# A two-layer attention and expert kernel on eight cores: constants split by first use, loads reordered, keys made batch by batch, fillers and instruction order placed anew

## The edit

The constants are split over three tiles: `early` now carries the identity and the block mask with the key and query weights, `for_values` the value weights with the two tiles that the value spreading needs, and `consts` the rest, loaded late. The two DMA queues issue in another order. The key tiles are made in a step each, with one scalar_tensor_tensor in place of a product and a sum, and the scores of a batch wait for that batch's tile only. ScalarE runs one Exp on a constant at the start. A new filler step, beat, waits for a top-k step and then runs three filler matmuls. ORDER is a new list, with 86 fill steps (306 before) and 28 beats. Some pairs of semaphores are merged and their counts doubled.

```diff
-CONSTS = dict(ident=P, centre=P, blk=HG, spread=REP, ownheads=NCH * VB, before=P, prio=E, prec=PART * NT, notfirst=1,
-              heads=H, headrow=D, lastrow=P)
-EARLY = dict(wk0=D, wv0=D, wq0=D)
+EARLY = dict(ident=P, blk=HG, wk0=D, wq0=D)
+VALUE = dict(wv0=D, spread=REP, ownheads=NCH * VB)
+CONSTS = dict(centre=P, before=P, prio=E, prec=PART * NT, notfirst=1, heads=H, headrow=D, lastrow=P)
...
         def _(e):
+            e.dma_start(mask_u8[:], mask.broadcast_to([P, B * KEYS]).rearrange("p (b k) -> p b k", b=B)).then_inc(s["mask_in"], 16)
             e.dma_start(early[:], early_d).then_inc(s["early_in"], 16)
-            e.dma_start(cols[:], cols_d).then_inc(s["cols_in"], 16)
-            e.dma_start(mask_u8[:], mask.broadcast_to([P, B * KEYS]).rearrange("p (b k) -> p b k", b=B)).then_inc(s["mask_in"], 16)
-            e.dma_start(maskT_u8[:], maskT).then_inc(s["rows_in"], 16)
-            e.dma_start(rows[:], rows_d.broadcast_to([P, sum(ROWS.values())])).then_inc(s["rows_in"], 16)
-            for j in range(1, NJ):
+            e.dma_start(ctx_sb[:], ctxT).then_inc(s["ctx_in"], 16)
+            e.dma_start(maskT_u8[:], maskT).then_inc(s["maskT_in"], 16)
+            e.dma_start(xs[:, 1], x[:, 1]).then_inc(s["x1_in"], 16)
+            e.dma_start(weights[:], weights_d).then_inc(s["weights_in"], 16)
+            e.dma_start(rows[:], rows_d.broadcast_to([P, sum(ROWS.values())])).then_inc(s["weights_in"], 16)
+            for j in range(2, NJ):
                 e.dma_start(xs[:, j], x[:, j]).then_inc(s["x_rest"], 16)
-            e.dma_start(weights[:], weights_d).then_inc(s["weights_in"], 16)
+            e.dma_start(consts[:], consts_d).then_inc(s["consts_in"], 16)
...
             e.dma_start(xs[:, 0], x[:, 0]).then_inc(s["x_in"], 16)
-            e.dma_start(ctx_sb[:], ctxT).then_inc(s["ctx_in"], 16)
-            e.dma_start(consts[:], consts_d).then_inc(s["consts_in"], 16)
+            e.dma_start(cols[:], cols_d).then_inc(s["mask_in"], 16)
+            e.dma_start(for_values[:], value_d).then_inc(s["value_in"], 16)
+            e.wait_ge(s["ones_set"], 1)
+            e.activation(table_in[:], ones[:, 0:1], ACT.Exp)
...
-            def kblk(_):
+            def kstand(_):
                 e.wait_ge(s["k0_copied"], 1)
                 e.tensor_tensor(k0_first[:], k0[:], first[:], ALU.mult).then_inc(s["k_step"], 1)
+                e.tensor_tensor(k0_fill[:], k0[:], mask_f[:], ALU.mult).then_inc(s["k_step"], 1)
                 e.wait_ge(s["k_step"], 1)
                 e.tensor_reduce(k0_stand[:], k0_first[:], AX, ALU.add).then_inc(s["k_step"], 1)
-                e.tensor_tensor(k0[:], k0[:], mask_f[:], ALU.mult).then_inc(s["k_step"], 1)
-                e.wait_ge(s["k_step"], 2)
-                e.tensor_tensor(k0_fill[:], masked[:], k0_stand[:, :, None].broadcast_to([P, B, KEYS]), ALU.mult).then_inc(s["k_step"], 1)
-                e.wait_ge(s["k_step"], 4)
-                e.tensor_tensor(k0[:], k0[:], k0_fill[:], ALU.add).then_inc(s["k_step"], 1)
-                e.wait_ge(s["k_step"], 5)
-                e.wait_ge(s["consts_in"], 16)
-                for b in range(B):
-                    e.tensor_tensor(kblk0[:, b], ...)
+            def kblk(b):
+                hold(e, "k_step", 3)
+                e.scalar_tensor_tensor(k0[:, b], masked[:, b], k0_stand[:, b:b + 1], k0_fill[:, b], ALU.mult, ALU.add).then_inc(s["k0_kept"], 1)
+                hold(e, "early_in", 16)
+                e.wait_ge(s["k0_kept"], b + 1)
+                e.tensor_tensor(kblk0[:, b], ...)
...
             def scores(n):
-                    hold(e, "kblk0_made", B)
+                    hold(e, "kblk0_made", b + 1)
...
             def eturn(n):
-                    hold(e, "consts_in", 16)
...
+            def beat(k):
+                hold(e, "topk_step", 2 * k + 1)
+                bank_free(e, "T0", f"beat@{k}")
+                for _ in range(BEAT):
+                    mm(T0, warm_in[:], warm_in[:, None, :].broadcast_to([P, 4, P]), start=True, stop=True, skip_group_check=True)
...
+BEAT = 3
-ORDER = """fillT0@35 fillT0@19 fillT0@16 fillT0@8 hstats@0 k0m@0 hroot@0 fillT0@21 k0c@0 fillT0@27 fillT0@17 hshift@0 hnorm@0 masks@0 xbias@0 hturn@0
-fillT0@26 hT@0 vm@0 fillT0@4 fillT0@6 fillT0@1 fillT0@0 fillT0@22 vkeep@0 fillT0@24 fillT0@11 fillM0@30 fillT0@15 fillM0@29 fillT0@5 kblk@0
-fillT0@18 hq@0 fillT0@14 hqT@0 vs0@0 hstats@1 sa@0 vs1@0 vmask@0 hroot@1 mx@0 sb@0 mx@1 vs2@0 fillT0@9 hshift@1 fillT0@7 subA@0 hnorm@1
...
+ORDER = """hstats@0 masks@0 hroot@0 k0m@0 fillT0@0 k0c@0 fillT1@1 fillT1@2 fillT1@3 fillM0@4 fillM1@5 fillM1@6 fillM0@7 hshift@0 kstand@0 hnorm@0 vm@0
+vkeep@0 hturn@0 hstats@1 fillT0@8 hT@0 hq@0 kblk@0 hroot@1 fillT0@9 hqT@0 vs0@0 kblk@1 kblk@2 sa@0 sb@0 xbias@0 vmask@0 fillM1@10 mx@0 vs1@0
+mx@1 k1m@0 vs2@0 hshift@1 subA@0 hnorm@1 subB@0 sa@1 vmask@1 sb@1 exp@0 mx@2 fillT1@11 hturn@1 mx@3 k1c@0 ta@0 hT@1 vmask@2 subB@1 ca@0 tb@0
...
+oT@2 mb@0 mbc@0 zturn@3 yroot@2 lg@2 zTc@3 ynorm@2 fillM1@17 gate@2 qkva@12 qkvb@13 qs@12 qs@13 qkva@14 gown@1 qkvb@15 gexp@2 qs@14 qs@15
...
+fillT1@65 q1c@0 qSa@0 ustats@2 vroot@1 fillT1@66 keepS@0 qSb@0 z2s@1 uroot@2 tk@0 fillM1@67 beat@0 tk@1 less@0 beat@1 x2p@2 tk@2 lturn@1
+lT@1 keepS@1 ask@1 beat@2 tk@3 q1c@1 exp1@0 qSa@1 beat@3 x2s@2 tk@4 vroot@2 beat@4 tk@5 fillT1@68 beat@5 tk@6 beat@6 tk@7 beat@7 ge@0 less@1
...
```

More of the change, by code:

```diff
@@ L63, in parts, with build @@
     return out
-def build(nc, x, ctxT, ctx_own, mask, maskT, consts_d, early_d, weights_d, cols_d, rows_d, vblk1_d, b2_d, w1T_d, w2_d, out):
+def build(nc, x, ctxT, ctx_own, mask, maskT, consts_d, early_d, value_d, weights_d, cols_d, rows_d, vblk1_d, b2_d, w1T_d, w2_d, out):
     with ExitStack() as stack:
@@ L72, in build @@
         consts = sb("consts", [P, sum(CONSTS.values())])
-        C = parts(consts, CONSTS)
         early = sb("early", [P, sum(EARLY.values())])
+        for_values = sb("for_values", [P, sum(VALUE.values())])
         weights = sb("weights", [P, sum(WEIGHTS.values())])
-        Wt = parts(weights, WEIGHTS) | parts(early, EARLY)
+        C = parts(consts, CONSTS) | parts(early, EARLY) | parts(for_values, VALUE)
+        Wt = parts(weights, WEIGHTS) | parts(early, EARLY) | parts(for_values, VALUE)
         cols = sb("cols", [P, sum(COLS.values())])
@@ L696, in hstats @@
             def hstats(j):
-                if j == 0:
-                    e.wait_ge(s["x_in"], 16)
+                if j < 2:
+                    e.wait_ge(s[("x_in", "x1_in")[j]], 16)
                 else:
-                    hold(e, "x_rest", 16 * (NJ - 1))
+                    hold(e, "x_rest", 16 * (NJ - 2))
                 hold(e, "h_xn", B * j)
@@ L733, in nm @@
                 e.wait_ge(s["pv_made"], u + 1)
[L734 to L736 removed]
+                hold(e, "pv_norm", 2 * u)
+                e.reciprocal(rden[:], pv[:, :, HD]).then_inc(s["pv_norm"], 1)
+                e.wait_ge(s["pv_norm"], 2 * u + 1)
                 hold(e, "o_turned", j - 1)
@@ L999, in end @@
                 e.tensor_tensor(fin[:, t], x3[:, t], vv[:], ALU.add).then_inc(s["f_fin"], 1)
-            walk(e, dict(masks=masks, kblk=kblk, kblk1s=kblk1s, vkeep=vkeep, vmask=vmask, wmix=wmix, b12b=b12b, hstats=hstats, mx=mx, subA=subA, subB=subB, hshift=shift_("x"), zshift=shift_("z"),
+            walk(e, dict(masks=masks, kstand=kstand, kblk=kblk, kblk1s=kblk1s, vkeep=vkeep, vmask=vmask, wmix=wmix, b12b=b12b, hstats=hstats, mx=mx, subA=subA, subB=subB, hshift=shift_("x"), zshift=shift_("z"),
                          nm=nm, xadd=xadd, zstats=zstats, qs=qs, red=red, soft=soft, softw=softw, wv=wv, res=res, ystats=ystats, gate=gate,
@@ L1306, in fill @@
                 return f
-            walk(e, dict({f"fill{bank}": fill(bank) for bank in ("T0", "T1", "M0", "M1")}, k0m=k0m, vm=vm, k1m=k1m, vs0=spread(0), vs1=spread(1), vs2=spread(2), wgm=wgm, wm0=merged(0), wm1=merged(1),
+            walk(e, dict({f"fill{bank}": fill(bank) for bank in ("T0", "T1", "M0", "M1")}, beat=beat, k0m=k0m, vm=vm, k1m=k1m, vs0=spread(0), vs1=spread(1), vs2=spread(2), wgm=wgm, wm0=merged(0), wm1=merged(1),
                          wm2=merged(2), wu0=upright(0), wu1=upright(1), b12t=b12t, hturn=hturn, hq=hq_, sa=scores(0), sb=scores(1),
@@ L1337 @@
[L1337 to L1340, removed]
@@ new lines @@
+tb@2 tc@2 mx@9 cc@2 sa@5 cb@2 subB@4 ta@3 tb@3 mx@10 ca@3 v@2 exp@4 subA@5 hstats@3 cb@3 tc@3 nm@2 cc@3 sb@5 sa@6 hroot@3 mx@11 ta@4 xbias@1
+tb@4 mx@12 v@3 cb@4 subA@6 ca@4 xbias@2 subB@5 hqT@2 exp@5 nm@3 sb@6 sa@7 mx@13 tc@4 ot@0 cc@4 mx@14 aT@0 ta@5 subA@7 ca@5 op@0 subB@6 tb@5
+xadd@0 tc@5 cb@5 v@4 hshift@3 zstats@0 cc@5 exp@6 zroot@0 nm@4 sb@7 sa@8 zshift@0 mx@15 v@5 znorm@0 subB@7 mx@16 hnorm@3 zbias@0 zturn@0
+subA@8 ta@6 nm@5 zTc@0 sb@8 sa@9 kblk1s@0 exp@7 mx@17 qkva@0 tb@6 ca@6 qs@0 qkvb@1 subB@8 tc@6 qkva@2 qs@1 cc@6 cb@6 mx@18 sb@9 subA@9 ta@7
@@ new lines @@
```

(31 more changed lines are left out.)

131 lines of the change are left out of this document (48 added, 83 removed).

## What the kernel has to compute

```python
x = x + _L0_xattn_ref(_layernorm(x), ctx, ctx, mask, Wq, bq, Wk, bk, Wv, bv, Wo, bo)      # 16 heads of 8, 77 keys, masked softmax
x = x + _L0_ffn_ref(_layernorm(x), ...)    # attention over the 4 batches (4 heads of 32), LN, MoE (8 experts, top 1, capacity), LN
x = x + _L1_xattn_ref(_layernorm(x), ctx, ctx, Wq, Wk)                                     # 16 heads, top 32 of 77 keys, softmax
x = x + _L1_ffn_ref(_layernorm(x), W_r, W_k, W_v, mu_r, mu_k)                              # token shift, sigmoid(r) * (relu(k)^2 @ W_v)

# in _L0_xattn_ref
scores = jnp.einsum('bnlh,bnph->bnlp', qm, km) / np.sqrt(HEAD_DIM)
scores = jnp.where(mask[:, None, None, :], scores, -1e8)
out = jnp.einsum('bnlp,bnph->bnlh', jax.nn.softmax(scores, -1), vm)

# in _L1_xattn_ref
cutoff = jax.lax.top_k(scores, 32)[0][..., -1:]
w = jax.nn.softmax(jnp.where(scores >= cutoff, scores, -jnp.inf), axis=-1)
```

## Where the time went without the edit

| what | value |
|---|---|
| median of 3 runs | 249.98 us (248.93 to 265.98) |
| the profiled execution's own time | 248.29 us |
| its span on the profiled (slowest) core | 246.5 us |
| PE, DVE, ACT, POOL busy | 92%, 81%, 37%, 36% |
| chain that ended last, by engine | PE 44%, DVE 35%, issue 6%, DMA 5%, POOL 4%, ACT 4% |
| chain, filler matmuls (L1304) into psT | 9% |
| filler matmuls into psT, all | 286, 78.6 us |
| loads, by size: consts 609 KB, early 192 KB, ctx 154 KB, first x 256 KB | 11.5, 4.6, 6.2, 5.5 us from issue to landing |

### One profiled run, no edit

One profiled execution on the slowest core, in us unless ns is written; L12 is line 12 of the kernel. 1 busy time (PEld: TensorE's weight loads), 2 busy tenths in 40 slices (PEclk: granted clock), 3 DMA queues, 4 the chain that ended last, 5 costly groups with the idle time before them and its releaser, 6 DMA issues.

```text
span 246.5 us, 4215 instructions; the slowest of 8 cores (242.1 to 246.5 us)
## 1 busy us (share of the span) xinstructions
PE 227.1 (92%) x1402; PEld 152.8 (62%) x1402; DVE 200.8 (81%) x781; ACT 90.4 (37%) x199; POOL 88.5 (36%) x108
## 2 busy tenths in 40 slices
PE   8289999999999999999999889879999979998796
PEld 5055577888778868986988534345444434554673
DVE  0578989798999999998889789966799997799521
ACT  0501696656567754566324502110021203102211
POOL 0121010011291757177749765711260151102210
PEclk9959999999999999999999999999999995999759
DMA  6899700000000000000000000000000000000000
GB/s 108 205 336 345 259 8 0 4 0 3 0 3 1 0 3 0 0 3 1 4 1 0 3 0 0 0 1 3 0 0 1 3 1 0 0 0 1 3 0 21
DMA packets 2517, 8.15 MB, mean 33 GB/s; under 512 B 619, under 2 KB 1344, under 8 KB 2240
## 3 DMA queue, kind: packets, MB, share of 16 engines
q1 hardware_dynamic: 2064, 6.84, 9.1%
q10 hardware_dynamic: 432, 1.04, 1.7%
HBM read 7.75 MB, written 0.13 MB: 32 GB/s over the span
## 4 chain that ended last, share of the span: by engine, by line
PE 44%; DVE 35%; issue 6%; DMA 5%; POOL 4%; ACT 4%; ACTq 0%; DVEq 0%; POOLq 0%
PE psT L1304 9%; PE psM L1126 8%; DVE w1T L915 6%; DVE top L913 5%; PE psT L1114 5%; DMA consts<-in_consts 5%; PE psM L1154 3%; PE psS L1102 3%; DVE top L708 2%; DVE macc L840 2%; PE psT L1016 2%; PE psM L1251 2%; POOL prod L338 2%; DVE sc L764 2%; DVE vals L787 2%
## 5 line engine op out<-in xcount | busy, mean ns | idle before, releaser
L1304 PE MATMUL psT<-warm_in 128*128 128x512 bf16 x286 | 78.6, 399 | 1.2 <-ACT pT L569 1.2
L1304 PEld LDWEIGHTS psT<-warm_in 128*128 128x128 bf16 x286 | 29.0, 104 | 34.8 <-issue 10.2
L1126 PE MATMUL psM<-vblk,pT 128*128 128x81 f32 (+1 forms) x320 | 38.1, 273 | 0.0
L1126 PEld LDWEIGHTS psM<-vblk,pT 128*128 128x128 f32 (+1 forms) x320 | 37.0, 192 | 1.4 <-issue 0.9
L708 DVE TENSOR_REDUCE top<-psS 128x8 f32<-128x616 f32 x32 | 24.8, 792 | 3.4 <-PE psS L1102 3.3
L338 POOL TENSOR_TENSOR prod<-qkv 128x512 f32<-128x512 f32 x16 | 20.2, 1289 | 14.3 <-DVE qkv L757 12.8
L1114 PE MATMUL psT<-consts,e 128*128 128x128 f32 (+1 forms) x160 | 23.5, 276 | 0.8 <-ACT pT L492 0.5
L1114 PEld LDWEIGHTS psT<-consts,e 128*128 128x128 f32 (+1 forms) x160 | 18.2, 142 | 6.9 <-issue 3.9
L475 ACT ACTIVATE e<-s 128x1232 f32<-128x1232 f32 x16 | 19.6, 1228 | 4.7 <-DVE s L720 3.9
L346 POOL TENSOR_TENSOR pair<-vals 128x256 f32<-128x256 f32 x16 | 13.2, 823 | 14.5 <-DVE vals L787 14.5
L314 POOL TENSOR_TENSOR rstd_x<-veps_x,power 128x4 f32<-128x4 f32 x4 | 4.2, 1039 | 39.6 <-DVE veps_x L694 39.6
(11 more groups left out here) (253 smaller groups left out, 393.5 us busy)
## 6 DMA issues: line engine op xcount, KB each, us to landing
w1T<-in_w1T SPq DMA_DIRECT2D x1, 2064.0 KB
w<-in_w SPq DMA_DIRECT2D x1, 2048.0 KB
xs<-in_x SPq DMA_DIRECT2D x3, 256.0 KB, 10.1
weights<-in_weights SPq DMA_DIRECT2D x1, 644.0 KB, 10.7
consts<-in_consts ACTq DMA_DIRECT2D x1, 609.0 KB, 11.5
rows<-in_rows SPq DMA_DIRECT2D x1, 576.0 KB
xs<-in_x ACTq DMA_DIRECT2D x1, 256.0 KB, 5.5
early<-in_early SPq DMA_DIRECT2D x1, 192.0 KB, 4.6
```

Source lines behind the costliest of these rows:

```text
L1126: ins = mm(pv_thrice[:, :, at:at + VB], pT[0:CHUNK[c], u % 2, c], v[:, None, :].broadcast_to([CHUNK[c], 3, VB]), start=(c == 0), stop=(c = ...
L1304: mm(dict(T0=T0, T1=T1, M0=M0, M1=M1)[bank], warm_in[:], warm_in[:, None, :].broadcast_to([P, 4, P]), start=True, stop=True, skip_group_ch ...
```

## Expected

Bound in turn by loads, by VectorE and TensorE together, then by VectorE's top-k and then TensorE. 249.4 - 4 (head) - 2 (end), middle 0 +- 2, gave 243.4 us; expected 243.0, range 237.5 to 247.

## Measured

The kernel now needs 1.4% less time.

The changed kernel took 245.35 us (median of 4 runs, 243.97 to 246.51) beside 251.37 us for the kernel before on the same chips; the ratio is 0.9859, 95% interval 0.9809 to 0.9908. It is faster, by 1.4%. (The ratio is not that of the two medians: it leaves out runs in a slower state, into which each of these kernels falls now and then.) The profiled execution took 244.67 us.

A forecast was written before the change was run, and what follows sets the result against it.

The forecast's parts named there:

- The head: Up to the first scores: they start near 17 us, 5 earlier, less about 0.8 for two key tiles; net -4 us.
- The sum: Statistics to 7.8 us, masks 3.1, normalization 1.8, so the first block's transpose at about 12.7 and first scores near 17.
- The milestone: Start of the first scores, used to measure the early gain: near 17 us, where it was 22.21.
- The middle: Part bound by VectorE and TensorE together: the same work in a new order, 0 +- 2 us.
- The end: VectorE's top-k, then TensorE: fewer fillers, paced by the top-k, give back about 2 us; lower clock has little left to take.
- The way to the other side: Three fillers per top-k step leave TensorE's clock at 0.50 through top-k and following blocks: 3 us lost, time 248 us.

## Looking back

### Why the prediction was wrong, though its time was near

The main cause of the measured outcome: the new order behind the first top-k step, with three fillers tied to each top-k step, kept TensorE's clock at 1.00 through the last 12 us, where it had been 0.50. From the first top-k step to the last result it takes 56.8 us in place of 61.6 (medians of the eight cores), and 4.5 of these 4.8 us come behind the last comparison with the top-k cutoff, where the clock differs. With this tail alone, on the old kernel, the ratio was 0.972; with those fillers taken out of the changed kernel the clock was 0.50 from about 188 us to the end and the ratio 1.005; and in a run with the old tail the one core whose clock happened to stay at 1.00 took 11.6 us for the last part, the others about 16. The rest of the change lost 2.0 us of this.

Point by point:

- Forecast: 243.0 us, 2.6% less than 249.4 (its terms add up to 243.4; the last 0.4 has none), most likely faster by over 2%. Measured: 245.35 us, within the range, and a ratio of 0.986. The direction was right, the gain about half of what was said, and its place was wrong. That the time fell within the range is luck: the gain at the end, 2.8 us larger than forecast, made up for one of two misses of 3 us, in the head and in the middle.
- The head, "first scores near 17, net -4". This step failed. The scores started at 19.1 on the slowest core, and the maximum behind them, VectorE's first over scores, at 22.2 in place of 23.1 (median): 0.9 us. The sum took the transpose at 12.7, with normalization right behind the statistics; it started at 15.67. ScalarE takes its steps in list order, and the copy of the projected keys, which needs the context, stands ahead of the normalization; the context had been moved from second place on ScalarE's queue to third on SyncE's and landed at 10.9 in place of 7.4 us. Even so the normalized block was there at 14.48; the last 1.2 us came from TensorE's queue, where eight fillers and the value projection stood between the key projection and the transpose. By the Trainium skill, TensorE: Matmul & The Clock Gate, Architectural detail: the array is 16× 32×32, not 1× 128×128, ACT and DVE queues are strict FIFO; the trace agrees, with xn at 12.84 directly behind the copy at 12.42. The sum had followed the removed load and not the ones that moved back. On VectorE the late context came through as waits of 0.65 us for the copied keys and 1.39 us for the value projection, until 15.88 us (slowest core); from there it worked without a wait to the first maximum. The start of the sum was misread too: the scores of the kernel before, at 22.21 on its slowest core, were taken to wait for all four key tiles, which were done at 21.10. What came later were ScalarE's copy of the queries, done at 21.98, and TensorE's value spreading, ahead of the scores in its queue:

```profile
21.24 1.04 PE L1044 MATMUL psT<-vsrc,consts 77*128 77x108 f32 x8
21.29 0.69 ACT L469 ACTIVATE q0T<-psM,cols 128x512 f32<-128x512 f32 x1 [6.38 <-PE psM L1092]
```

Two more runs bear on the head: with the new loads and key code but the whole old order the kernel was not faster at all (1.000, first maximum 1.5 us later than before), and with the context load moved back to ScalarE's queue the first maximum stayed at 22.3, since the value constants then ended the wait.
- The milestone, the first scores, was wrong as well. The first score product is TensorE's; the engine that bounds this part is VectorE. Up to 36 us it had 24.3 us of work behind it before (core 2) and 23.7 us after (core 3): no lead.
- The middle, "same work in a new order, 0". Failed by 2.9 us: from the first maximum to the first top-k step it takes 156.2 to 156.3 us in every kernel that walks the whole old list there, whichever loads it has, and 158.8 to 159.8 us in every one that walks the new list without more fillers. That it is the list is shown by these. The loss is busy time of VectorE: 139.66 us between these marks on core 2 in place of 136.84 (idle for 19.4 in place of 19.1), and 137.21 with the new loads and key code in the old order. Of it, 0.8 us is the fourth key tile, put off from before the first maximum (so that of the head's 0.9 us hardly any was a gain), and most of the rest is operations of the same shape that ran longer: 16 products that weight values took 13.1 us in place of 11.7, and each of the five longest ran beside a GpSimd operation. No run moved them away from GpSimd's, so that this is the reason is not shown, nor which place in the new list would have to change. The new list has stretches of 3.4 to 6.8 us at clock 0.50 between 125 and 175 us on every core, but with the fillers doubled there, and those stretches gone on four cores, the top-k began 4.8 us later still. Over the whole page VectorE is busy for 202.2 us in place of 200.8. The key code is no saving in steps: four scalar_tensor_tensor steps replace a product and a sum.
- The end, "about 2 us, a lower clock has little left to take". The mechanism was the wrong one and the term too small: 4.8 us. The rows with clock 0.50 from 232 to 240 us were read as given, when they were what could be won. Fewer fillers in front of products while the top-k runs (the forecast read them at 200 to 215 us) gave almost nothing: from the first top-k step to the last cutoff comparison the kernels take 45.5 us before and 45.2 after.
- The way to the other side, clock 0.50 through the whole top-k for want of fillers, and 3 us lost against the kernel before. It did not happen with three fillers a step (TensorE busy 13.5 of 20 us from 180 to 200 us, clock 1.00). It is what happens with none: then the part behind the first top-k step takes 63.8 us, 2.2 more than before and 7.0 more than with them.

### What to carry to other kernels

A stretch with a low granted clock in the rows of the kernel before is a price to be won back: look up how long the same instructions take at the other level (here 20 products, 4.3 and 2.3 us), and ask of every change what keeps TensorE busy in the stretch ahead. When loads are reordered, follow each load that moves back to the first step that needs it, and that step's place in its engine's queue, before counting what the load that moves forward releases; measure the lead on the engine that bounds the part (here the first maximum on VectorE), not on the first product, and count the work that was put behind the mark. When a new order loses time without more waits, compare the busy time of the same operations. And fillers can be tied to the pace of the engine that bounds: here 84 of them, three a top-k step, held a clock that 169 unpaced ones had lost (how much of that is the tie and how much their places, no run shows).

### What the runs showed of the hardware that was not expected

- Busy share alone did not tell when the clock falls. In the kernel before it fell at 224.5 us on core 2 after TensorE had been busy for 1.95 of the 3 us from 221 to 224; in the changed kernel the same core was busy for 1.67 of 4 us from 224 to 228 and stayed at 1.00. And with the new loads and the whole old order, one core of eight kept its clock in the tail while the other seven ran the same program at 0.50. What decides between them is open.
- The clock can stay low with much work behind it: without the fillers tied to the top-k steps TensorE was busy for 7.80 of the 10 us from 215 to 225 and stayed at 0.50.
- A short VectorE operation can take as long as a GpSimd one beside which it runs. In the changed kernel one scalar_tensor_tensor of the key code took 1.31 us (19.49 to 20.80) where the ones before it took 0.29, while GpSimd added a bias from 19.43 to 20.70; in the kernel before a cast that takes 0.16 us elsewhere took 1.26 us beside the same GpSimd addition, and of 16 value weightings of one shape in the changed kernel (core 2) the shortest took 0.68 us and the longest 1.76. No run took them apart.
